# A graph kernel in stages: first loads of two edge sweeps asked for before the stage ends

## The edit

The first eight `ed` loads of sweep one are issued by SyncE at the end of the sorting block, and the waits for the scatters go from GpSimd to SyncE, ahead of these loads. The first eight `ed`, eight `ilb` and four `ef` loads of sweep two are issued at the start of the node stage; their buffers and semaphores are made earlier for that. The sweeps' own load steps return without a load for these groups.

```diff
--- before.py
+++ after.py
@@ -67,6 +67,7 @@
 
 
         slots_d = nc.dram_tensor("slots_d", [P * NT, ROW], F32, kind="Internal").ap()
+        sd2 = slots_d.rearrange("(p t) w -> p t w", p=P)
         f_d = nc.dram_tensor("f_d", [NT, P], F32, kind="Internal").ap()
         xt_d = nc.dram_tensor("xt_d", [NPAD, XT], F32, kind="Internal").ap()
         tab_d = nc.dram_tensor("tab_d", [NPAD, TW], F32, kind="Internal").ap()
@@ -195,6 +196,7 @@
         in_w = sem("in_w")
         in_er = [sem("in_er0"), sem("in_er1")]
         in_f = sem("in_f")
+        ed_in = [sem(f"ed_in{c}") for c in range(U)]
         in_f2 = sem("in_f2")
         pads_set = sem("pads_set")
         pads_ready = sem("pads_ready")
@@ -482,9 +484,6 @@
                         for k in range(min(QC, EC - b * NS - q * QC)):
                             g.indirect_dma_start(slots_d[:, :], bass.IndirectOffsetOnAxis(ap=stage_pos[:, q, k:k + 1], axis=0),
                                                  stage[:, q, k, :], None).then_inc(scattered[q], 16)
-                g.wait_ge(padded, 16 * PADC)
-                for q in range(QUADS):
-                    g.wait_ge(scattered[q], 16 * sum(min(QC, EC - b * NS - q * QC) for b in range(NBATCH)))
 
             @block.scalar
             def _(act):
@@ -701,12 +700,16 @@
                     sp.dma_start(xt_d[q * P:q * P + P, :], xrow).then_inc(xt_out, 16)
                 sp.wait_ge(xt_out, 16 * NB)
 
+                sp.wait_ge(padded, 16 * PADC)
+                for q in range(QUADS):
+                    sp.wait_ge(scattered[q], 16 * sum(min(QC, EC - b * NS - q * QC) for b in range(NBATCH)))
+                for c in range(U):
+                    sp.dma_start(ed[:, c, :, :], sd2[:, c * 2:c * 2 + 2, D:ROW]).then_inc(ed_in[c], 16)
+
             assert loads[0] == NLOADS, loads[0]
 
 
 
-
-        sd2 = slots_d.rearrange("(p t) w -> p t w", p=P)
 
         sorting.close()
         sweep1 = ExitStack()
@@ -719,7 +722,6 @@
         aw = sb("aw", [P, R, 2, P], scope=sweep1)
         ft = sb("ft", [2, U, P], scope=sweep1)
 
-        ed_in = [sem(f"ed_in{c}") for c in range(U)]
         xg_in = [sem(f"xg_in{c}") for c in range(U)]
         srow_ready = sem("srow_ready")
         s_done = sem("s_done")
@@ -779,9 +781,10 @@
             def _(sp):
                 def load(g, c, n):
 
-                    if not first(g, U):
-                        sp.wait_ge(a_done, g - (U - 1))
-                        sp.wait_ge(ft_turned, g - (U - 1))
+                    if first(g, U):
+                        return
+                    sp.wait_ge(a_done, g - (U - 1))
+                    sp.wait_ge(ft_turned, g - (U - 1))
                     sp.dma_start(ed[:, c, :, :], sd2[:, bass.ds(g * 2, 2), D:ROW]).then_inc(ed_in[c], 16)
 
                 def keep_turned(g, c, n):
@@ -905,6 +908,12 @@
         sweep1.close()
         p1h = sb("p1h", [P, NB, 3 * MUL], F32R)
         p1l = sb("p1l", [P, NB, 3 * MUL], F32R)
+        sweep2 = ExitStack()
+        ilb = sb("ilb", [P, U, GE], scope=sweep2)
+        ef = sb("ef", [P, R, 2, D], scope=sweep2)
+        ed2 = [sem(f"ed2_{c}") for c in range(U)]
+        ilb_in = [sem(f"ilb_in{c}") for c in range(U)]
+        ef_in = [sem(f"ef_in{r}") for r in range(R)]
         nodes = ExitStack()
         rcp = sb("rcp", [P, 2, 2], scope=nodes)
         hb = sb("hb", [P, 2, D], scope=nodes)
@@ -1151,6 +1160,11 @@
                 def row_out(q):
                     sp.wait_ge(row_ready, q + 1)
                     sp.dma_start(tab_d[bass.ds(q * GE, GE), :].rearrange("(k p) w -> p k w", p=P), tabrow[:, :, :]).then_inc(tab_out, 16)
+                for c in range(U):
+                    sp.dma_start(ed[:, c, :, :], sd2[:, c * 2:c * 2 + 2, D:ROW]).then_inc(ed2[c], 16)
+                    sp.dma_start(ilb[:, c, :].rearrange("p (k e) -> p k e", k=2), f_d[c * 2:c * 2 + 2, :].partition_broadcast(P)).then_inc(ilb_in[c], 16)
+                for r in range(R):
+                    sp.dma_start(ef[:, r, :, :], sd2[:, r * 2:r * 2 + 2, 0:D]).then_inc(ef_in[r], 16)
                 written_pairs(sp, (0, row_out))
                 sp.wait_ge(tab_out, 16 * (NB // 2))
 
@@ -1165,9 +1179,6 @@
 
 
         nodes.close()
-        sweep2 = ExitStack()
-        ilb = sb("ilb", [P, U, GE], scope=sweep2)
-        ef = sb("ef", [P, R, 2, D], scope=sweep2)
         hs = sb("hs", [P, 2, P], scope=sweep2)
         oh = sb("oh", [P, R, 2, P], scope=sweep2)
         ohs = sb("ohs", [P, 2, 2, SH - 1, P], scope=sweep2)
@@ -1179,9 +1190,6 @@
         dot = sb("dot", [P, 2, 2, 3, P], scope=sweep2)
         mm_sb = sb("mm_sb", [P, 2, 2, D + P], scope=sweep2)
 
-        ed2 = [sem(f"ed2_{c}") for c in range(U)]
-        ilb_in = [sem(f"ilb_in{c}") for c in range(U)]
-        ef_in = [sem(f"ef_in{r}") for r in range(R)]
         xj_in = [sem(f"xj_in{r}") for r in range(R)]
         issue2 = sem("issue2")
         oh_ready = sem("oh_ready")
@@ -1220,19 +1228,20 @@
             def _(sp):
                 def load(g, c, n):
 
-                    if not first(g, U):
-                        sp.wait_ge(oh_sh_ready, g - (U - 1))
-                        sp.wait_ge(dot_mul, g - (U - 1))
+                    if first(g, U):
+                        return
+                    sp.wait_ge(oh_sh_ready, g - (U - 1))
+                    sp.wait_ge(dot_mul, g - (U - 1))
                     sp.dma_start(ed[:, c, :, :], sd2[:, bass.ds(g * 2, 2), D:ROW]).then_inc(ed2[c], 16)
-                    if not first(g, U):
-                        sp.wait_ge(ohT_ready, g - (U - 1))
+                    sp.wait_ge(ohT_ready, g - (U - 1))
                     sp.dma_start(ilb[:, c, :].rearrange("p (k e) -> p k e", k=2), f_d[bass.ds(g * 2, 2), :].partition_broadcast(P)).then_inc(ilb_in[c], 16)
 
                 def load_factors(g, c, n):
 
-                    if not first(g, R):
-                        sp.wait_ge(w_done, g - (R - 1))
-                        sp.sem_inc(issue2, 1)
+                    if first(g, R):
+                        return
+                    sp.wait_ge(w_done, g - (R - 1))
+                    sp.sem_inc(issue2, 1)
                     sp.dma_start(ef[:, c % R, :, :], sd2[:, bass.ds(g * 2, 2), 0:D]).then_inc(ef_in[c % R], 16)
                 pipelined(sp, (0, load), (1, load_factors), ring=U)
 
```

## The program it belongs to

```python
# layer 1: attention over the edges
emb = x @ W + b
e = exp(leaky_relu(s_node[src] + t_node[dst], 0.1))
row_sum = segment_sum(e, src, N)
x = layernorm(x + segment_sum(e[:, None] * emb[dst], src, N) / row_sum[:, None])
# layer 2: per node, then per edge, then summed per node
pre, xn = linear(x), linear(gated(x))
s0 = concat(p0[src], p0[src], dot(p1[src], p1[dst]) / 3)
w = ssp(edge_attr @ W_f1) @ W_f2 * (ssp(s0 @ W_s1) @ W_s2)
edge_feat = combine(w, xn[dst], edge_sh)      # 512 features per edge
x = layernorm(2 * x + linear(segment_sum(edge_feat, src, N) + xn))
```

## Where the time went without the edit

| what | value |
|---|---|
| the profiled execution | 1128.39 us, span 1126.7 us |
| TensorE busy | 934.2 us (83%) |
| sorting block | 0 to about 239 us |
| DMA share at 233 to 234 us, 234 to 239 us | 0.46, 0.00 |
| sweep one: first and last start of its 166 gathers (L805) | 241.6 and 449.9 us, 0.95 us each |
| node stage | about 467 to 538 us |
| DMA share, 470 to 480 and 480 to 500 us | 0.00, 0.12 |
| sweep two, 700 to 1040 us: TensorE busy, granted clock, DMA share | 332.24 of 340 us, 1.00, 0.82 |
| TensorE's granted clock 538 to 558 us, 560 to 700 us | 0.50, 0.99 |

### Profiler output for the unedited kernel

One profiled execution on the slowest core, in us unless ns is written; L12 is line 12 of the kernel. 1 busy time (PEld: TensorE's weight loads), 2 busy tenths in 40 slices (PEclk: granted clock), 3 DMA queues, 4 the chain that ended last, 5 costly groups with the idle time before them and its releaser, 6 DMA issues. The chain is left out here.

```text
span 1126.7 us, 23187 instructions
## 1 busy us (share of the span) xinstructions
PE 934.2 (83%) x5515; PEld 603.3 (54%) x5516; DVE 836.5 (74%) x2094; ACT 619.1 (55%) x1929; POOL 721.7 (64%) x859
## 2 busy tenths in 40 slices
PE   4666779529999999587399999999999999999863
PEld 1133323115455554376277767676767676777543
DVE  7875554317787777795288888888888888888657
ACT  3344444203233333275378787878787878787620
POOL 5777777757777777010477777777777777777500
PEclk9676899759999999899599999999999999999995
DMA  9645566647777777111878887888888788887302
GB/s 334 259 190 205 227 232 236 239 142 212 211 212 212 213 215 204 25 66 66 285 238 260 259 259 247 250 258 247 259 256 250 248 256 259 249 258 245 120 1 94
DMA packets 130322, 239.34 MB, mean 212 GB/s; under 512 B 58069, under 2 KB 70907, under 8 KB 130141
## 3 DMA queue, kind: packets, MB, share of 16 engines
q0 software_dynamic: 39840, 164.07, 45.1%
q1 hardware_dynamic: 90044, 74.39, 21.2%
q10 hardware_dynamic: 384, 0.28, 0.1%
HBM read 184.55 MB, written 54.12 MB: 212 GB/s over the span
## 5 line engine op out<-in xcount | busy, mean ns | idle before, releaser
L1250 POOL DMA_INDIRECT ring<-tab_d,ed x166 | 165.5, 997 | 67.3 <-issue 41.4
L888 PE MATMUL ps<-ring,aw 128*128 128x512 f32 x332 | 184.6, 644 | 22.3 <-DVE aw L836 13.6
L805 POOL DMA_INDIRECT ring<-xt_d,ed x166 | 158.9, 957 | 59.7 <-issue 39.6
L1299 PE MATMUL ps<-oh,mm_sb 128*128 128x128 f32 x1328 | 185.1, 283 | 4.5 <-DVE acc L1437 4.5
L483 POOL DMA_INDIRECT slots_d<-stage,stage_pos x157 | 156.4, 996 | 47.9 <-issue 45.7
L1299 PEld LDWEIGHTS ps<-oh,mm_sb 128*128 128x128 f32 x1328 | 167.4, 193 | 20.7 <-issue 13.7
L1353 ACT ACTIVATE ohs<-oh,ed 128x128 f32<-128x128 f32 x498 | 161.0, 386 | 0.0
L1364 ACT ACTIVATE dot<-ring,ed 128x128 f32<-128x128 f32 x498 | 153.6, 387 | 0.0
L1301 PE MATMUL ps<-ohs,mm_sb 128*128 128x384 f32 x332 | 135.0, 488 | 0.0
L1258 POOL TENSOR_TENSOR dot<-dot 128x256 f32<-128x256 f32 x83 | 60.7, 732 | 95.9 <-ACT dot L1364 95.9
L596 PE MATMUL ps<-wf,x 32*128 32x512 f32 x320 | 72.2, 826 | 51.1 <-ACT stage L525 36.8
(11 more groups left out here) (234 smaller groups left out, 1772.5 us busy)
## 6 DMA issues: line engine op xcount, KB each, us to landing
ef<-slots_d SPq DMA_DIRECT2D x83, 512.0 KB
ilb<-f_d SPq DMA_DIRECT2D x83, 128.0 KB
tab_d<-tabrow SPq DMA_DIRECT2D x5, 896.0 KB, 3.6
ed<-slots_d SPq DMA_DIRECT2D x166, 8.0 KB, 3.6
ring<-xt_d,ed POOLq DMA_INDIRECT x166, 3.8
ring<-tab_d,ed POOLq DMA_INDIRECT x166, 5.1
xt_d<-x SPq DMA_DIRECT2D x10, 257.0 KB, 3.4
out<-outrow SPq DMA_DIRECT2D x5, 512.0 KB, 2.8
```

The source lines that it names most:

```text
L805: gp.indirect_dma_start(xg[:, c, k, :], None, xt_d[:, :], bass.IndirectOffsetOnAxis(ap=ed[:, c, k, JD:JD + 1].bitcast(I32), axis=0))\
L888: pe.matmul(ps[:, 2 * u, :], aw[:, r, k, :], xg[:, c, k, 0:D], start=(alone or k == 0), stop=(alone or k == 1))
L1250: gp.indirect_dma_start(xj[:, r, k, :], None, tab_d[:, :], bass.IndirectOffsetOnAxis(ap=ed[:, c, k, JD:JD + 1].bitcast(I32), axis=0))\
L1299: pe.matmul(psA[:, P * m:P * m + P], mm_sb[:, u, k, P * m:P * m + P], oh[:, c % R, k, :], start=((alone or k == 0) and m == 0), stop=False)
```

## Forecast, written ahead of the run

The starts of the two sweeps were taken to bound the kernel where the change acts. Gains of 1.7 and 5.0 us sum to 6.7 us off 1128.84, so 1122.0 us, range 1117.5 to 1125.8.

## Measured

Run time went down by 0.86%.

The change made the kernel faster: a median of 1121.12 us against 1131.47 us in the same comparison (five runs each), ratio 0.9914, 95% interval 0.989 to 0.9938. Measured once more, beside 16 runs of the kernel before, the ratio was 0.9933, 0.991 to 0.9956. The profiled execution took 1121.12 us. Against the kernel before in the same comparison the change takes off 9.7 us by the first ratio (0.0086 x 1131.47) and 7.6 us by the second (0.0067 x 1129.45).

What follows compares the result with a forecast made beforehand.

Steps and rivals of the forecast that it cites:

- Second sweep, the first gather 2.1 us earlier: Start of sweep two: without the scalar load behind the barrier, the first gather starts at about 539.0 instead of 541.16.
- Second sweep, the landing of the first gathers: Start of sweep two: with factor loads moved, the second gather lands at about 544.7; products 5.0 us earlier in all.
- way to no change: Both starts: eight issues cancel sweep one's gain, crowding gathers leave sweep two 2.1 us: 1126.7 us; within 0.5% given 0.35.
- TensorE's slow start: Start of sweep two: TensorE's slow-clock start moves along with the products, 5.0 us earlier in all.
- The node stage as a place for these loads: Node stage: its transfers idle, so sweep two's first loads can be done there; no separate size given.
- First sweep, 1.7 us from taking the load out from behind the barrier: Start of sweep one: barrier opens no earlier, at about 239; the gather follows by some 0.6 us, 1.7 us less.
- What is kept to the end: Both sweeps: sweep one's 166 gathers run without pause, sweep two is paced by TensorE, 98% busy; 6.7 us kept.

Runs made afterwards that it cites:

- second sweep's part alone: Kernel before plus only sweep two's first scalar, index and factor loads issued in the node stage; sweep one starts as before: ratio 0.996, 0.9942 to 0.9978.
- first sweep's part alone: Kernel before plus only the scatter waits moved to SyncE and sweep one's first eight scalar loads behind them: ratio 0.9982, 0.9963 to 1.0001.

## Afterwards

### Why the prediction was right

**The outcome.** The kernel got faster by 0.67% to 0.86% in two measurements (ratios 0.9933 and 0.9914; 1121.12 us, where 1122.0 with 1117.5 to 1125.8 was forecast). The forecast took 6.7 us off 1128.84; the two measurements have 7.6 and 9.7 us off, from 1129.45 and 1131.47, so the two times lie closer together than the two gains. The main cause is the start of the second sweep over the edges: from the last store of the node table to the first products of gathered rows the kernel took 15.21 us and now takes 11.06, 4.15 us less. The start of the first sweep gives another 2.35 us. With the second sweep's part alone the kernel took 0.996 of the time before, with the first sweep's part alone 0.9982; the sum of the two starts, 6.5 us, is 0.58% of 1129 us.

**Second sweep, the first gather 2.1 us earlier.** Right: it follows the last store by 4.71 us instead of 6.64, 1.93 us less, because the edge scalars that it reads are already in place when the barrier at the end of the node stage opens.

**Second sweep, the landing of the first gathers.** Right in kind. The forecast was that the gathers landed late because the 512 KB factor loads were issued among them, and that the first products would come 5.0 us earlier in all; it was 4.15 us in the profile of the change, and 4.6 us in that of the second sweep's part alone. With only the four factor loads put back behind the barrier, the way from the first gather to the first products went from 6.35 to 9.35 us and the median landing of the first eight gathers from 5.2 to 7.4 us, and the kernel took 0.9987 of the time before instead of 0.9933. So of this start's gain most hangs on the factors, which no instruction was waiting for. Their first use in the kernel before waited for TensorE:

```profile
557.65 1.23 DVE L1411 TENSOR_TENSOR ps<-ps,ef 128x1024 f32<-128x1024 f32 x1 [0.93 <-PE ps L1340]
```

They were on the path by their transfers alone, which ran on the same DMA engines as the gathers'. (How much the index loads, issued in the same microseconds, add to the delay was not tested by itself.) While the first gathers were landing, these engines were busy throughout before and had time left after, as two windows of the kernel before and then two of the kernel after show (stretch, its length, busy time of the five engines, granted clock, DMA share, of which 1 is all engines busy, GB/s):

```profile
543.00:545.00 2.00, 1.15 (x4) 0.64 (x2) 0.00 (x0) 0.00 (x0) 1.39 (x3) 0.50 1.03 336
545.00:547.00 2.00, 0.00 (x0) 0.00 (x0) 0.00 (x0) 0.00 (x0) 1.70 (x2) 0.50 1.02 383
539.00:541.00 2.00, 0.43 (x2) 0.00 (x0) 0.00 (x0) 0.00 (x0) 1.66 (x2) 0.50 0.77 244
541.00:543.00 2.00, 0.00 (x0) 0.00 (x0) 0.00 (x0) 0.00 (x0) 1.43 (x2) 0.50 0.88 276
```

The forecast had the landing too short: by its times the second gather, which the products wait for, would have been issued at 540.3 us and landed at 544.7, in 4.4 us; in the change it took 5.0 (issued at 538.76 us, products at 543.83). Its measure was the quickest of the first eight gathers before, 4.0 us, which was issued at 556.73 us, apart from the others. So the gathers do crowd each other somewhat, as the forecast's way to no change had it, but keep most of the gain. TensorE's slow start moved along, as forecast: its granted clock rose from 0.50 to 1.00 (from 1.2 to 2.4 GHz), to stay there for the sweep, 32.6 us after the last store before and 29.6 us after it in the change.

**The node stage as a place for these loads.** The forecast took its DMA to be idle, and it was: 3 MB went in before the first store of the table, the DMA share reaching 0.98 in one stretch of 6 us, and the stage took 67.76 us against 67.62. A second profile of the change had 69.89 us; but the kernel with the first sweep's part alone, which has no loads in that stage, had 70.50, so what the loads cost there is less than the profiles can tell.

**First sweep, 1.7 us from taking the load out from behind the barrier.** The sum was near (2.35 us measured), but by luck: the reason was not right. The forecast let the barrier stand where it was, at about 239 us, and took the load and its landing, 2.66 us, out from behind it. In fact the barrier moved. The waits for the scatters left GpSimd, and that alone brought it forward: with the waits moved and the loads left in the sweep, the first load was issued 5.63 us after the last scatter's issue instead of 7.68, and the first gather came 2.03 us earlier than before. Asking for the scalars ahead added only 0.32 us, because SyncE's eight issues (3.97 us) now held the barrier, as the forecast had said they would: SyncE waited 0.2 us there. With only one of the eight loads asked for ahead the barrier opened 5.6 us, and the first gather came 6.39 us, after the last scatter's issue, against 7.99 with eight. SyncE also saw the scatters land at 233.96 us, not at 235.

The Trainium skill, page "DMA: Bandwidth & Descriptors", section "Anatomy of one DMA — SWDGE (gpsimd) path", puts the fixed cost of such a transfer at about 2.0 us, most of it the receipt of the last write, and adds the bytes at 436 GB/s: an estimate of 2.6 us for a scatter of 128 rows of 520 floats. The trace is near it: SyncE saw the last scatter landed 2.83 us after the start of its issue (231.13 us), 1.87 us after its end.

**What is kept to the end.** The forecast passed both gains on in full. For the second sweep the profiles bear that out. The first products of gathered rows start the sweep, and the last of the 83 start near its end; the rows are of the kernel before, of the change with the four factor loads back behind the barrier, and of the change (first and last start us):

```profile
L1400 DVE TENSOR_TENSOR prod<-ps,ring x83: 946/948/958, 549.7 to 1070.3; 128x768 f32<-128x768 f32 x83
L1406 DVE TENSOR_TENSOR prod<-ps,ring x83: 948/949/958, 546.1 to 1067.3; 128x768 f32<-128x768 f32 x83
L1409 DVE TENSOR_TENSOR prod<-ps,ring x83: 944/947/958, 543.8 to 1064.7; 128x768 f32<-128x768 f32 x83
```

From the last store of the table (534.52, 532.03 and 532.77 us) to the last products it took 535.7, 535.3 and 531.9 us: of the change's 4.15 us at the start 3.9 are left at the end. The kernel with the first part alone took 535.2 us, the five profiles of kernels that ask for all these loads ahead 529.4 to 532.2.

For the first sweep the profiles bear it out in part. From the last scatter's issue to the first instruction of the node stage it took 235.6 us before and 236.0 with the second sweep's part alone; six profiles of kernels with the waits moved to SyncE lie between 233.1 and 235.1, with 233.9 and 235.1 in two profiles of the change. The forecast let the gathers set the pace of this sweep. They do follow one another without a pause, but TensorE was busy as well, 172.08 of the 180 us from 260 to 440 us in the kernel before. With only one of the eight loads asked for ahead the last gather came 4.7 us earlier than before (213.9 us after the last scatter's issue against 218.6), the end of the sweep only 1.6 us (234.0 against 235.6). What goes with the difference is TensorE's granted clock at the end of the sweep, here in the kernel before and with the first part alone:

```profile
440.00:466.00 26.00, 18.47 (x70) 9.84 (x68) 16.90 (x65) 5.73 (x24) 8.42 (x9) 1.00 0.46 104
440.00:466.00 26.00, 18.43 (x58) 9.48 (x56) 15.47 (x55) 5.12 (x23) 5.96 (x7) 0.87 0.39 83
```

It was 1.00 (2.4 GHz) before and in the two profiles that gained most, 2.5 and 2.6 us, and 0.80 to 0.93, so in part at 1.2 GHz, in the four that gained 0.5 to 1.7 us. It was also 0.87 with the second sweep's part alone, which leaves this sweep as it was, so it isn't shown that an earlier start brings the lower clock.

The node stage wanders in the same way: in its second eight microseconds the granted clock was 0.78 in the kernel before (stage 67.62 us), 0.75 and 0.69 in the two profiles of the change (67.76 and 69.89 us) and 0.60 with the first part alone (70.50 us). The Trainium skill, page "TensorE: Matmul & The Clock Gate", section "What's actually happening", says that the number of matmuls that run slow at a start varies from run to run of one kernel; these profiles agree, with 0.75 and 0.69, and 2.1 us between two node stages, in the same kernel.

Of the 7.3 us between the spans of the kernel before and of the change, then, 1.7 lie in the first sweep, 3.9 in the second and 1.7 behind its last products, where the change does nothing; a second profile of the change has only 0.4 us there. The timed ratios are what shows that the gains are kept in the time: for both parts together clearly, for the first part alone only just (0.9982, its interval ends at 1.0001).

### What to carry to other kernels

When a stage starts with loads, look not only for the load that the first instruction waits for, but also for large loads that nothing waits for yet: issued in the same microseconds as the first gathers, four of 512 KB delayed the first products by 3 us here, and an earlier stage with idle DMA took them at no cost that its length shows. Ahead of a barrier, issue only what the first group needs: eight issues of half a microsecond each held it 1.6 us longer than one. An engine that comes late to a barrier for reasons of its own shouldn't also carry waits that an idle engine can take.

### What was not expected of the hardware

GpSimd came to the barrier at the end of the sorting block some 4.7 us after the end of its last scatter's issue although it had nothing left to wait for. With the waits moved to SyncE and the loads left in the sweep it was from 232.29 us to a barrier that opened just before 236.96, with one load asked for ahead from 231.73 to just before 236.39. It came 2 us later in the kernel before, where it first waited for its scatters, which SyncE in the changed kernel saw landed 1.9 us after that issue; so there too it came some 4.8 us after the last thing that it waited for. What it does in that time the traces don't show; that GpSimd is the one that is late follows from the other engines' idle times, not from a row that names it.
